# First-layer keys projected for two pairs at a time, and all projections split on GpSimd

**Profile.** One profiled execution on the slowest core, in us unless ns is written; L12 is line 12 of the kernel. 1 busy time (PEld: TensorE's weight loads), 2 busy tenths in 40 slices (PEclk: granted clock), 3 DMA queues, 4 the chain that ended last, 5 costly groups with the idle time before them and its releaser, 6 DMA issues. The chain is left out here.

```text
span 1428.4 us, 39322 instructions
## 1 busy us (share of the span) xinstructions
PE 1405.8 (98%) x14538; PEld 972.8 (68%) x14538; DVE 1120.5 (78%) x3005; ACT 1074.2 (75%) x2625; POOL 638.0 (45%) x920
## 2 busy tenths in 40 slices
PE   8999999999999999999999999998999999999998
PEld 7666766766666666766666676676667667666666
DVE  6777887887887887887887887767878778878875
ACT  5877777777777777777777777767777777777775
POOL 2344544544544544544444444443445445444442
PEclk9999999999999999999999999999999999999998
DMA  2000000000000000000000000100000000000001
GB/s 56 21 2 7 7 2 7 8 2 7 8 2 8 5 4 7 5 5 8 2 7 7 2 4 2 29 0 5 2 7 8 2 7 8 2 7 4 2 2 31
DMA packets 19581, 11.05 MB, mean 8 GB/s; under 512 B 7864, under 2 KB 19136, under 8 KB 19392
## 3 DMA queue, kind: packets, MB, share of 16 engines
q1 hardware_dynamic: 19392, 8.53, 2.2%
HBM read 7.48 MB, written 1.05 MB: 6 GB/s over the span
## 5 line engine op out<-in xcount | busy, mean ns | idle before, releaser
L407 POOL TENSOR_SCALAR a_prob<-a_prob,a_recip 128x128 f32<-128x128 f32 (+7 forms) x768 | 567.3, 752 | 699.8 <-DVE a_recip L688 698.8
L590 ACT ACTIVATE a_prob<-a_prob,a_neg_max 128x128 f32<-128x128 f32 (+7 forms) x768 | 595.2, 775 | 141.9 <-DVE a_neg_max L668 135.8
L668 DVE CUSTOM_DVE_ANT_0 a_prob<-scores,att_rel 128x128 f32<-128x128 f32 (+7 forms) x768 | 550.1, 754 | 119.7 <-PE scores L484 119.4
L528 PE MATMUL O<-a_PT,att_V 128*64 128x512 f32 (+3 forms) x2304 | 433.8, 498 | 0.0
L511 PEld LDWEIGHTS TP<-ident,a_prob 64*128 64x128 f32 x4040 | 249.2, 138 | 135.3 <-issue 127.8
L511 PE MATMUL TP<-ident,a_prob 64*128 64x64 f32 x4040 | 308.2, 230 | 0.9 <-POOL a_prob L407 0.7
L484 PE MATMUL scores<-a_Kh,a_Qh 64*128 64x512 f32 (+3 forms) x1152 | 287.2, 393 | 4.6 <-DVE a_Ql L656 2.8
L599 ACT ACTIVATE a_PT<-TP 128x128 f32<-128x128 f32 (+3 forms) x382 | 187.2, 490 | 104.6 <-PE TP L511 51.7
L484 PE MATMUL scores<-a_Kl,a_Qh 64*128 64x512 f32 (+3 forms) x1152 | 256.9, 345 | 0.0
L484 PE MATMUL scores<-a_Kh,a_Ql 64*128 64x512 f32 (+3 forms) x1152 | 251.9, 344 | 0.0
L528 PEld LDWEIGHTS O<-a_PT,att_V 128*64 128x64 f32 x2304 | 140.3, 136 | 161.4 <-issue 114.6
(11 more groups left out here) (125 smaller groups left out, 1613.4 us busy)
## 6 DMA issues: line engine op xcount, KB each, us to landing
x<-L_attn_inputs SPq DMA_DIRECT2D x4, 256.0 KB, 4.8
att_raw<-L_attn_W_qkv SPq DMA_DIRECT2D x16, 64.0 KB, 2.6
att_raw<-L_attn_W_qkv SPq DMA_DIRECT2D x32, 32.0 KB, 1.9
att_w_o<-L_attn_W_out SPq DMA_DIRECT2D x16, 64.0 KB, 2.0
out<-x SPq DMA_DIRECT2D x1, 1024.0 KB, 5.1
a_wv<-L_attn_W_qkv SPq DMA_DIRECT2D x1, 512.0 KB, 5.8
a_wv<-L_attn_Wv SPq DMA_DIRECT2D x1, 512.0 KB, 3.5
att_raw<-L_attn_Wq SPq DMA_DIRECT2D x8, 64.0 KB, 2.0
```

Of the source, the lines that this page charges most:

```text
L407: nc.gpsimd.tensor_scalar(p, p, self.recip[:, h, e % 4:e % 4 + 1], 0.0, ALU.mult, ALU.add)\
L528: mm = nc.tensor.matmul(core.O[h * D:(h + 1) * D, lo:512], self.V[:, b * QT + k, j * D:(j + 1) * D], self.PT[g][:, h, k, lo:512], start=(k ...
L590: nc.scalar.activation(p[:, 0:nk], p[:, 0:nk], ACT.Exp, bias=self.neg_max[:, h, e % 4:e % 4 + 1], scale=-1.0, accum_out=self.row_sum[:, h, ...
L668: nc.vector.tensor_tensor_reduce(out=self.prob[h][s % 4][:, 0:nk], in0=core.S[h][:, 0:nk], in1=self.rel[:, SEQ - nk:SEQ], scale=-slope / 8 ...
```

**Starting point.**

- Time before, median of three: 1428.04 us (1427.94 to 1428.23)
- The profiled execution's own time: 1430.22 us
- Its span in the trace: 1428.4 us
- VectorE subtractions for lo, queries: 96, 685 ns each
- VectorE subtractions for lo, keys: 96, 671 ns each
- ScalarE copies for hi, keys: 96, 605 ns each
- GpSimd scaling, 768 instructions: 567.3 us, 752 ns each
- Granted TensorE clock, 60 to 1340 us: 1.00

**Computes.**

```python
# layer one: 32 query heads, 16 key heads (each serves 2 query heads), alibi bias
# layer two: 16 query heads, 16 key heads, no bias; both causal
q, k, v = norm(x) @ W_q, norm(x) @ W_k, norm(x) @ W_v      # head size 64
x = x + softmax(q @ k.T / 8 + bias, causal) @ v @ W_out
# then, not touched: a gated feed-forward part after layer one,
# a mixture of 8 experts with a capacity after layer two
```

**Patch.** In layer one the keys of two pairs (two key heads, 64 rows each) are projected by one product. ScalarE copies every projection whole into a stage in SBUF, and GpSimd splits it from there: a copy for hi, and a subtraction for lo. A key projection of layer one is split in two parts of 64 partitions, one for each pair, and a transfer issued by SP copies hi and lo to the other 64 partitions (256 KB). The units go in another order: both pairs, then the next batch entry. Scores wait for the split queries and for the transfer (layer one) or the split keys (layer two). In layer one m = 3 is projected in step 2 instead of step 0. VectorE splits only the first projections of each layer, before the loop. Buffers of the normalization are shared with others to make room.

```diff
@@ -219,9 +230,11 @@
         self.w_hi, self.w_lo, self.w_o = memory.w_hi, memory.w_lo, memory.w_o
         self.w_q, self.w_k, self.w_out, self.slopes = w_q, w_k, w_out, slopes
         self.alibi = slopes is not None
+        self.shared = nq == 2
         self.pairs = nq * KVH // 2
         self.units = BATCH * self.pairs
         self.n = self.units * QT
...
+        self.K0 = [sb(f"K0{k}", [P, 2, 512], F32R) for k in range(3 if self.shared else 2)]
+        self.K1 = [sb(f"K1{k}", [P, 2, 512], F32R) for k in range(2 if self.shared else 1)]
         self.Qh1, self.Ql1 = (sb(n, [P, 512], F32R) for n in ("Qh1", "Ql1"))
-        self.Kh1, self.Kl1 = (sb(n, [P, 512], F32R) for n in ("Kh1", "Kl1"))
-        self.prob = [[sb(f"prob{h}{i}", [P, SEQ]) for i in range(4)] for h in range(2)]
+        self.stage = [sb(f"stage{k}", [P, 512]) for k in range(3)]
...
-    def projected(self, s):
-
+    def place(self, u):
...
+        if self.shared:
+            return u // 4 * 2 + u % 2, u // 2 % 2
+        return u // 2, u % 2
+
+    def last_unit(self, p):
+        return p // 2 * 4 + 2 + p % 2 if self.shared else 2 * p + 1
+
+    def projected(self, s, slot):
+
+
+        u, t = s // QT, s % QT
         if t not in (0, 2) or not 0 <= u < self.units:
             return ()
-        return ((u, 2), (u, 3)) if t == 0 else ((u, 0), (u, 1))
+        if not self.shared:
+            pj = (u, 2 + slot) if t == 0 else (u + 1, slot)
+        elif t == 0:
+            pj = ((u, 2) if u % 2 == 0 else (u + 1, 0)) if slot == 0 else None
+        else:
+            pj = (u, 3) if slot == 0 else (u + 1, 1)
+        return (pj,) if pj is not None and pj[0] < self.units else ()
...
+    def parts(self, u, m):
+
+        if m % 2 == 0 and self.shared:
+            return ((u, slice(0, D)), (u + 1, slice(D, P)))
+        return ((u, slice(0, P)),)
 
     def split_count(self, u, m):
-        return 4 * u + m
+
+        if m % 2:
+            return 2 * u + m // 2 + 1
+        return 4 * (u // 2) + m + u % 2 + 1 if self.shared else 2 * u + m // 2 + 1
+
+    def stage_of(self, u, m):
+        if self.shared:
+            return self.stage[2 if m % 2 == 0 else (2 * u + m // 2) % 2]
+        return self.stage[self.index[u, m] % 3]
+
+    def wait_stage(self, act, u, m):
+
+        r = self.index[u, m]
+        if self.shared:
+            wait(act, *((self.queries_split, self.split_count(u, m) - 2) if m % 2 else
+                        (self.keys_split, self.split_count(u, m) - 1)))
+        else:
+            wait(act, *((self.keys_split, (r - 3) // 2 + 1) if m % 2 else (self.queries_split, (r - 4) // 2 + 1)))
...
+    def keys_of(self, u, half):
+
+        if half == 0:
+            return self.K0[u % (3 if self.shared else 2)]
+        return self.K1[u % 2 if self.shared else 0]
...
-        if self.nq == 2:
-            for twice in range(2):
-                sp.dma_start(raw[:, 1, twice * D:(twice + 1) * D], self.w_k[:, p * D:(p + 1) * D]).then_inc(loaded, 16)
+        if self.shared:
+            if p % 2 == 0:
+                sp.dma_start(raw[:, 1, :], self.w_k[:, p * D:(p + 2) * D]).then_inc(loaded, 16)
...
+    def swap(self, sp, u, half):
+
+        sp.wait_ge(self.keys_split, self.split_count(u, 2 * half))
+        there, here = slice(0, D), slice(D, P)
+        if u % 2 == 0:
+            there, here = here, there
+        keys = self.keys_of(u, half).bitcast(F32)
+        sp.dma_start(keys[there, :, :], keys[here, :, :]).then_inc(self.swapped[u % 2][half], 16)
+
     def sync(self, sp):
+        if self.shared:
+            for u in range(0, self.units, 2):
+                for half in range(2):
+                    for j in range(2):
...
         nc, k = self.core.nc, p % 2
-        pool.wait_ge(self.raw_loaded[k], 48 * (p // 2 + 1))
+        keyed = not self.shared or p % 2 == 0
+        pool.wait_ge(self.raw_loaded[k], (48 if not self.shared else 32 if keyed else 16) * (p // 2 + 1))
...
@@ -409,13 +511,51 @@
+        rounded = [0]
+
+        def split(u, m, part=0):
+
+            if (u, m) in self.index:
+                rounded[0] += 1
+                unit, rows = self.parts(u, m)[part]
+                alone = rows != slice(0, P)
+                if alone:
+                    pool.wait_ge(self.normed, 2 * (e + 1))
+                self.split(pool, u, m, part, self.rounded, rounded[0])
+                if alone:
+                    pool.wait_ge(self.keys_split, self.split_count(unit, m))
+
         for e in range(self.n):
-            p = (e + 14) // (BATCH * QT)
-            if e % (BATCH * QT) == 2 and 2 <= p < self.pairs:
+            u, t = e // QT, e % QT
+            norm(e)
+            if t == 0:
+                split(u, 2)
+            if t == 1:
+                split(u, 3)
+            if t == 2 and not self.shared:
+                split(u + 1, 0)
+            if t == (2 if self.shared else 3):
+                split(u + 1, 1)
+            if self.shared and u % 2 == 1 and t in (0, 3):
+                split(u + 1, 0, t // 3)
+            if self.shared and t == 3:
+                split(u, 2, 1)
+            p = u // 4 * 2 + u % 4 if self.shared else u // 2 + 1
+            if t == 4 and (u % 4 >= 2 if self.shared else u % 2 == 0) and 2 <= p < self.pairs:
                 self.pool_weights(pool, p)
-            norm(e)
         for g in range(3):
             self.norm.apply(pool, self.group + g)
+
+    def split(self, eng, u, m, part, sem, count):
+
+        unit, rows = self.parts(u, m)[part]
+        hi, lo = (x[rows] for x in self.split_of(unit, m))
+        whole = self.stage_of(u, m)[rows, :]
+        eng.wait_ge(self.taken, self.index[u, m] + 1)
+        eng.tensor_copy(hi, whole).then_inc(sem, 1)
+        eng.wait_ge(sem, count)
+        eng.tensor_tensor(lo, whole, hi.bitcast(F32), ALU.subtract)\
+            .then_inc(self.queries_split if m % 2 else self.keys_split, 1)
...
-        def project(u, m):
-            p, b, k = u // BATCH, u % BATCH, (u // BATCH) % 2
-            part, half = 1 - m % 2, m // 2
+        def project(u, m, s, slot):
+
+
+            p, b = self.place(u)
+            k, part, half = p % 2, 1 - m % 2, m // 2
             tok = slice(b * SEQ + half * 512, b * SEQ + (half + 1) * 512)
-            if m == 0:
+            if half == 0:
                 wait(pe, self.w_ready, p + 1)
-            if half == 0:
-                wait(pe, self.split_lo, self.split_count(u, m) - 2 + 1)
-            elif u > 0:
-                wait(pe, self.maxed, 2 * (QT * u - 1) + m % 2 + 1)
-            else:
-                wait(pe, self.split_lo, self.split_count(u, m) - 2 + 1)
-            if m != 2:
-                e = (QT * (u - 1) - 2, QT * (u - 1) - 1, None, QT * u - 3)[m]
+            if s is not None:
+                if s % QT == 0 and s > 0:
+                    wait(pe, self.maxed, 2 * (s - 1) + slot + 1)
+                else:
+                    wait(pe, self.taken, self.before_it[u, m] + 1)
+                e = s - 4 + slot if s % QT == 2 else s - 3 if slot == 1 else -1
                 if e >= 0:
                     self.wait_emptied(pe, self.fill["turn", e, 1, 1])
...
@@ -459,16 +599,18 @@
         def scores(s):
             u, t = s // QT, s % QT
             if t % 4 == 0:
-                wait(pe, self.split_lo, self.split_count(u, 1 if t == 0 else 3) + 1)
+                m = t // 2
+                pe.wait_ge(self.queries_split, self.split_count(u, m + 1))
+                if self.shared:
+                    pe.wait_ge(self.swapped[u % 2][m // 2], 16 * (u // 2 + 1))
+                else:
+                    pe.wait_ge(self.keys_split, self.split_count(u, m))
             products = []
             for c in self.chunks(s):
                 k0, k1 = c * 512, min((c + 1) * 512, (t + 1) * P)
...
@@ -478,8 +620,12 @@
                     c, part, q, k, k0, k1 = products[i]
                     if part == 0:
                         wait(pe, self.maxed, 2 * (s - 1) + h + 1)
-                        if t == 4 and c == 1 and h == 0 and u + 1 < self.units:
-                            wait(pe, self.split_lo, self.split_count(u + 1, 1) + 1)
+                        if t == 4 and c == 1 and h == 0:
+                            for slot in range(2):
+                                if pj := self.projected(s - 2, slot):
+                                    wait(pe, self.taken, self.index[pj[0]] + 1)
+                                elif u > 0:
+                                    self.wait_emptied(pe, self.fill["turn", s - 6 + slot, 1, 1])
                     rows = slice(h * D, (h + 1) * D)
                     mm = nc.tensor.matmul(core.S[h][:, k0:k1], q[rows, :], k[rows, 0:k1 - k0],
                                           start=(part == 0), stop=(part == 2))
...
 
-        def project(u, m):
-            wait(act, self.projects, self.split_count(u, m) + 1)
-            nc.scalar.activation(self.split_of(u, m)[0][:], core.S[m % 2][:, 512:1024], ACT.Copy)\
```

(174 more changed lines are left out.)

**Forecast.** TensorE, busy 98% of the span, was taken to bound the loops: 1428.0 - 25.6 (projections) + 5 (late queries) + 4 (first keys) = 1411 us, then 1409 for removed pressure on the score banks; range 1397 to 1425.

**Effect.** Slower: a run takes 1.0% more time than it did.

| | before | after |
|---|---|---|
| Time, median | 1428.13 us (1427.94 to 1430.41, 4 runs) | 1443.09 us (1442.39 to 1443.58, 4 runs) |
| Ratio to before, 95% interval | | 1.0101 (1.0088 to 1.0113) |
| The profiled execution's own time, its span | 1430.22, 1428.4 us | 1442.39, 1440.2 us |

The kernel got 15.0 us slower. 1409 us was forecast, faster, in a range of 1397 to 1425.

The account below looks back on a forecast made before the run.

Parts of the forecast that it names:

- 32 key projections less: Layer one's 32 units: half of 64 key projections leave TensorE, 32 x 0.80 us = 25.6 us won.
- Time is won only by taking instructions from it: TensorE in the loops: matmuls follow one another as fast as issued, so only removing its instructions wins time.
- GpSimd's split of a projection of 128 x 512: GpSimd: 1.27 us for the subtraction and an estimated 0.65 us for the copy, so 1.92 us.
- Four of them fit into a unit: GpSimd in each unit: its other splits, four per unit, fit in its idle time.
- late queries of tokens 512 to 1023: Second-half queries, split until about 507.55, needed by TensorE at 507.57: 0.1 us on each of 48 units, 5 us.
- The slower case that was named: 256 KB swap takes 4.8 us: keys 1.3 us late (16 units), queries 0.3 us (48): 1441 us; slower at 0.09.
- the first keys before the two loops: Before the loops: waits for two splits and a transfer, about 3 us in layer one, 1 us in layer two.

**Why the prediction was wrong.**

**The main cause.** The forecast took 25.6 us off because layer one has 32 key projections less, of 0.80 us each, on an engine (TensorE) that is busy 98% of the span. The work did go: in a unit of layer one (a pair of query heads of one batch entry, steps 0 to 7 of 128 queries), the distance from the scores of step 0 to those of step 1 fell from 3.78 to 3.08 us. But beside TensorE runs a chain that the change leaves as it was: output product, sum into x on VectorE, reciprocal of the last unit's step 7 behind that sum, 2.2 us of scaling of that step's probabilities on GpSimd, and then their transposes on TensorE. In one unit of the trace before, the chain ended at 500.41 us and TensorE came to it at 500.46; without the second projection TensorE comes early and waits, and the distance from step 1 to step 2 grew from 2.30 to 2.99 us. That is shown by moving the reciprocal alone ahead of the sum: the changed kernel fell from 1443.09 to 1421.7 us, below the kernel before, a unit of layer one from 27.10 to 26.39, and the waits of the transposes for the scaling from 17.5 us to 1.5. The kernel before gained only 1.7 us from the same move (1425.98 us).

**The step that failed.** "Time is won only by taking instructions from it" was read as if every instruction taken from TensorE won its time, and the wait of the transposes for the scaling, to which TensorE would then come earlier, was put at nothing. Here a projection taken away won only as much as the next chain to the same place had to spare. This slack was 0.05 us in the trace before the change, and with the reciprocal moved in the kernel before, a unit got 0.07 us shorter: the chain was touching already. The stretch that was looked at was steps 2 to 4, where TensorE is bound by its own work, and the saving falls in step 0. The Trainium skill (Perfetto Trace Analysis, Identifying the Most-Contended Engine) says that the busy share of matmuls is not a good measure of how close one is to the roofline. No run here measures the roofline; of the slack the share told nothing in these traces, for it read 98% before, 97% after and 98% with the reciprocal moved.

**What the forecast had right.** GpSimd's split of a projection of 128 x 512 (a copy for hi, a subtraction for lo) takes 1.89 us, 1.92 in the forecast. Four of them fit into a unit: with sharing taken back and the splits left on GpSimd, a unit took 27.03 us against 27.00. For late queries of tokens 512 to 1023 a tenth of a microsecond was put down for each unit of both layers: the distance from step 3 to step 4, which needs them, grew by 0.08 us in layer one and 0.01 in layer two.

**The slower case that was named.** The way to a slower kernel that the forecast named (transfers that land after 4.8 us, queries 0.3 us late in every unit, 1441 us) met the time by luck and not by its cause. (Its keys split by 504.0 us would land 4.8 us later at 508.8 us, not 508.9.) A transfer of 256 KB landed after 2.8 us, and TensorE waited for one once, for 4.2 us, before the first scores.

**The rest of the loss.** With the reciprocal moved the kernel still took 12.7 us more than the 1409 us forecast. The account of the profiled executions, cut at the starts of VectorE's first maximum of a step, in us after minus before (28 steady units, because the first three and the last differ):

| stretch | after - before |
|---|---|
| up to the first maximum of layer one | +2.7 |
| layer one, first three units | +2.3 |
| layer one, 28 units | +3.2 (forecast -19.6: 28 x (0.1 - 0.8)) |
| layer one, last unit | +0.8 |
| between the layers | +0.8 |
| layer two, first three units | +2.5 |
| layer two, 12 units and the last | +1.2 |
| behind the last maximum | -1.7 |
| sum (spans 1440.2 - 1428.4) | +11.8 |

The spans differ by 11.8 us and the medians by 15.0, in the main because the profiled execution of the kernel before was 2.1 us over its median and that of the changed kernel 0.7 under. The gain behind the last maximum is hardly one of the change, which leaves that code as it was: the trace before has 10.3 us at half clock there (1413.3 to 1423.6 us), the one after none until its last 0.2 us.

The 28 units alone miss the forecast by 22.8 us. With the reciprocal moved they take 16.9 us less than before instead of 3.2 more. Outside the steady units about 10 us were lost by the last maximum; 4 were forecast, for the first keys before the two loops. Moving the splits without the sharing cost 10.2 us (1437.92 against 1427.71), and only about 1.3 of it in the profile lie in the steady units of the two layers. That the starts are where much of it goes is read from the table and not isolated: with TensorE kept busy through its idle time there, the time stayed at 1442.77 us, and without sharing, with the late splits of the first units given back to VectorE, it was 1437.19 against 1437.92. The granted clock may explain a part, by an estimate that no run tests: of 13 timed executions of the kernel before, the four with a mean granted clock of 0.998 took 1427.5 us (median) and the four with 0.996 took 1429.2, so 0.8 us for each thousandth. The median was 0.997 before, 0.993 after and 0.990 with the reciprocal moved, which makes about 3 of the 15.0 us and about 6 of the 12.7. Where in those executions the lower clock lay is not on record, and what the starts and ends cost by themselves stays open.

**What to carry to other kernels.**

An engine that is busy 98% of the time is not proof that an instruction taken from it wins its time: go to the very step where the instruction goes, and look at what the next instruction there waits for, and how long before it that became ready. If the spare time is smaller than the saving, only the spare time is won, unless the chain is shortened in the same change. Here the chain hung on one short instruction (a reciprocal of 0.16 us) that stood behind a longer wait in the order of its engine, and moving it was worth 21 us in the changed kernel, 1.7 us in the one before.

**What the runs showed of the hardware.**

- A transfer of 256 KB between halves of the partitions landed after 2.8 us; the four 256 KB loads into x at the start, issued one behind the other, took 4.6 us in the same kernel.
- GpSimd's splits took 1278 to 1286 ns for the subtraction and 608 to 610 ns for the copy, on 64 partitions as on 128; the same subtraction between the layers took 1274 ns in the kernel before.
- The granted clock fell from its upper to its lower level (0.50, 1.2 GHz) at 43.9 us, at the start of layer one's loop, while TensorE stood waiting for the first transfer (4.2 us, until 44.3 us), and stayed there until 54.2 us. With transposes in that idle time the stretch at the lower level was 3.5 us (53.4 to 56.9 us), and the first units of the two layers were 1.5 and 1.8 us shorter, but not the time of the kernel (1442.77 us against 1443.09).
